# Softplus by one function of ScalarE, loops written out and 44 C products on VectorE, in a state space block with a feed-forward block

**Trace summary.** The page is one execution under the profiler, slowest core; times in us unless marked ns, Lnnn a source line. Parts: engine busy times, 40 slices in busy tenths (PEclk is TensorE's granted clock), DMA queues, the critical chain, the costliest instruction groups (busy, mean ns, idle before and its releaser), DMA issues. The chain is left out here.

```text
span 5344.5 us, 78097 instructions
## 1 busy us (share of the span) xinstructions
PE 4819.1 (90%) x21964; PEld 3313.7 (62%) x21964; DVE 4883.6 (91%) x4117; ACT 3542.1 (66%) x7757; POOL 3924.5 (73%) x1818
## 2 busy tenths in 40 slices
PE   8789898898988988889898898877999999999999
PEld 3455555555555555555555555555788888888888
DVE  7999999999999999999999999997788888888887
ACT  3777878778788787877877778765444444444442
POOL 5999999999999999999999999997222322223221
PEclk9899999999999999999999999988999999999999
DMA  7555565655555555555555555555001010110100
GB/s 249 173 187 186 179 197 175 190 190 173 192 177 194 190 172 192 179 188 183 185 190 175 192 184 180 184 167 185 27 31 33 29 35 29 31 33 29 35 29 28
DMA packets 402710, 745.76 MB, mean 140 GB/s; under 512 B 44083, under 2 KB 44211, under 8 KB 402198
## 3 DMA queue, kind: packets, MB, share of 16 engines
q1 hardware_dynamic: 401590, 738.08, 42.4%
q0 software_dynamic: 736, 3.41, 0.2%
HBM read 698.05 MB, written 43.26 MB: 139 GB/s over the span
## 5 line engine op out<-in xcount | busy, mean ns | idle before, releaser
L739 POOL TENSOR_TENSOR slot<-du,b_row 128x1024 f32<-128x1024 f32 x1024 | 2396.3, 2363 | 23.6 <-issue 15.5
L1119 DVE TENSOR_TENSOR_SCAN decays<-decays,state,slot 128x1024 f32<-128x1024 f32 x656 | 1539.0, 2346 | 59.1 <-ACT slot L970 58.3
L961 ACT ACTIVATE decays<-delta,rate 128x512 f32<-128x512 f32 x2048 | 1326.9, 679 | 23.8
L1250 PEld LDWEIGHTS y_ps<-ident,slot 128*128 128x128 f32 x8192 | 969.9, 146 | 336.5 <-issue 221.3
L1250 PE MATMUL y_ps<-ident,slot 128*128 128x128 f32 x8192 | 1058.2, 281 | 101.0 <-POOL slot L746 76.4
L1175 PE MATMUL work_ps<-h_t,win 128*128 128x512 f32 x2048 | 962.9, 614 | 83.9 <-ACT zs L839 34.7
L746 POOL TENSOR_TENSOR slot<-slot,c_row 128x1024 f32<-128x1024 f32 x368 | 868.6, 2360 | 131.6 <-ACT state L948 125.4
L1640 POOL TENSOR_TENSOR hq<-hid,qinv 128x1408 f32<-128x1408 f32 x63 | 163.3, 2593 | 1029.9 <-DVE qinv L1666 1029.9
L1119 DVE TENSOR_TENSOR_SCAN slot<-decays,state,slot 128x1024 f32<-128x1024 f32 x368 | 857.2, 2339 | 26.0 <-ACT slot L970 25.9
L1125 DVE TENSOR_TENSOR slot<-decays,c_row 128x1024 f32<-128x1024 f32 x656 | 801.9, 1222 | 54.5 <-DVE decays L1119 0.5
L1175 PEld LDWEIGHTS work_ps<-h_t,win 128*128 128x128 f32 x2048 | 385.9, 196 | 531.8 <-issue 431.2
(11 more groups left out here) (283 smaller groups left out, 7980.9 us busy)
## 6 DMA issues: line engine op xcount, KB each, us to landing
b_row<-b_c_rows SPq DMA_DIRECT2D x1024, 256.0 KB, 3.9
c_row<-b_c_rows SPq DMA_DIRECT2D x1024, 256.0 KB, 3.7
win<-in_w_in SPq DMA_DIRECT2D x256, 256.0 KB, 4.3
xt<-in_x SPq DMA_DIRECT2D x16, 1024.0 KB, 7.4
xr<-in_x SPq DMA_DIRECT2D x64, 256.0 KB, 4.1
x_after_mamba<-xr SPq DMA_DIRECT2D x64, 256.0 KB, 4.3
xa<-x_after_mamba SPq DMA_DIRECT2D x64, 256.0 KB, 2.8
xres<-x_after_mamba SPq DMA_DIRECT2D x64, 256.0 KB, 2.7
```

Of the source, the lines that this page charges most:

```text
L739: pool.tensor_tensor(slot[:, u % SLOTS, :, :], du[:, p % 2, :, :], two(b_row[:, u % BC_RING, :]), ALU.mult).then_inc(S["ub_ready"], 1)
L961: act.activation(decay[u % 2][:, i, :], delta[:, p % 2, i, :], ACT.Exp, scale=rate[:, 2 * p + i, n:n + 1]).then_inc(S["decay_ready"], 1)
L1119: dve.tensor_tensor_scan(d if u in DVE_C else h, d, h, state[:, 2 * p, n:n + 1], ALU.mult, ALU.add).then_inc(S["scan_done"], 1)
L1250: op = pe.matmul(y_ps[i][:, s, :], slot[:, u % SLOTS, i, s * P:(s + 1) * P], ident[:, :], is_transpose=True, start=False, stop=(n == N - 1 ...
```

**Starting point.**

- measured, median of 3 (lowest to highest): 5,346.54 us (5,343.88 to 5,351.52)
- the profiled execution's span: 5,344.5 us, 78,097 instructions
- 0 to 3,740 us: the state space block, with the rounding of the weights in its first chunk
- 1,000 to 2,000 us, busy: TensorE 887.04, VectorE 954.83, ScalarE 792.82, GpSimd 951.18 us; granted clock 0.97
- 2,000 to 3,000 us, busy: TensorE 888.20, VectorE 958.49, ScalarE 788.89, GpSimd 953.98 us; granted clock 0.98
- 3,740 to 5,345 us, busy: the feed-forward block: TensorE 1,576.22, VectorE 1,335.18, ScalarE 678.87, GpSimd 432.85 us of 1,605
- instruction DMA: 2.24 MB and 2.02 MB on two queues

**Reference program.**

```python
xz = x @ W_in.T
xc, z = jnp.split(xz, 2, axis=-1)               # 1024 channels each
xc = silu(causal_depthwise_conv(xc, W_conv))    # 4 taps
dbc = xc @ W_xproj.T                            # dt 32, B 16, C 16
delta = jax.nn.softplus(dlt @ W_dt.T + b_dt)
A = -jnp.exp(A_log)
deltaA = jnp.exp(delta[..., None] * A)
deltaBx = delta[..., None] * Bm[:, :, None, :] * xc[..., None]
h = dA * h + dBx                                # scan over the 8192 rows, 16 states
y = einsum(h, c) + xc * D
out = (y * silu(z)) @ W_out.T
...
x = x + ga * mamba(layernorm(x) * (1 + ca) + sa)
x = x + gb * ffn(layernorm(x) * (1 + cb) + sb)
```

**Patch.** ScalarE takes Softplus of a pair of blocks straight from the two work banks into delta, in four visits a chunk, and then asks for the table of exponentials again. Abs, Exp, the add and Ln on ScalarE and three operations on VectorE for each block are gone, with their buffer and semaphores. The two blocks of a pair lie in different banks. All positions and banks are laid out anew; VectorE has 44 of the 64 C products instead of 41. Both hardware loops are written out.

```diff
 BANK = {
...
-    ("d", 0): 1, ("d", 1): 1, ("d", 2): 1, ("d", 3): 1, ("d", 4): 1, ("d", 5): 1, ("d", 6): 1, ("d", 7): 1,
...
+    ("c", 0): 1, ("c", 1): 1, ("c", 2): 0, ("c", 3): 0, ("c", 4): 0, ("c", 5): 1, ("c", 6): 0, ("c", 7): 1, ("d", 0): 0,
+    ("d", 1): 1, ("d", 2): 0, ("d", 3): 1, ("d", 4): 0, ("d", 5): 1, ("d", 6): 0, ("d", 7): 1, ("h", 0): 1, ("h", 1): 1,
...
 PE_STEPS = {
-    0: [("d", 3, 0)], 2: [("y", 6, -1)], 3: [("z", 5, 0), ("y", 7, -1)], 6: [("o", (0, 0), -1)],
...
-    10: [("o", (1, 0), -1)], 11: [("o", (1, 1), -1), ("d", 4, 0)], 12: [("o", (1, 2), -1)], 13: [("o", (1, 3), -1)],
-    16: [("o", (2, 0), -1)], 17: [("o", (2, 1), -1)], 18: [("o", (2, 2), -1), ("d", 5, 0)], 19: [("o", (2, 3), -1)],
...
-    28: [("i", 1, 1), ("d", 6, 0)], 29: [("c", 0, 1)], 31: [("c", 1, 1)], 32: [("i", 2, 1)], 33: [("y", 1, 0)],
-    34: [("i", 3, 1)], 35: [("c", 2, 1), ("y", 2, 0)], 36: [("i", 4, 1), ("d", 7, 0)], 37: [("c", 3, 1)],
...
-    50: [("c", 7, 1), ("y", 4, 0)], 51: [("z", 0, 1), ("y", 5, 0)], 53: [("x", 0, 1)], 54: [("d", 0, 1), ("z", 1, 1)],
-    56: [("d", 1, 1), ("z", 2, 1)], 57: [("z", 3, 1)], 58: [("d", 2, 1)], 60: [("z", 4, 1)],
+    1: [("d", 3, 0)], 2: [("z", 5, 0), ("y", 6, -1), ("y", 7, -1)], 5: [("o", (0, 0), -1), ("z", 6, 0)],
+    6: [("o", (0, 1), -1)], 7: [("o", (0, 2), -1), ("o", (0, 3), -1)], 8: [("o", (1, 0), -1)],
+    9: [("z", 7, 0), ("o", (1, 1), -1)], 11: [("o", (1, 2), -1)], 12: [("o", (1, 3), -1)], 13: [("d", 4, 0)],
...
+    34: [("i", 3, 1)], 35: [("c", 2, 1), ("y", 2, 0)], 36: [("i", 4, 1)], 37: [("d", 6, 0), ("d", 7, 0)],
...
+    53: [("d", 0, 1)], 54: [("d", 1, 1)], 55: [("z", 1, 1)], 58: [("z", 2, 1)], 59: [("z", 3, 1)], 61: [("z", 4, 1)],
+    62: [("d", 2, 1)],
 }
 ACT_STEPS = {
-    0: [("sp_ln", 2, 0), ("xd", 0, 0)], 1: [("ln_sum", 0, 1), ("ln_sum", 1, 1), ("z_out", 4, 0)],
-    2: [("y_out", 6, -1)], 3: [("y_out", 7, -1)], 4: [("ln_sum", 2, 1), ("sp_exp", 3, 0)],
-    5: [("sp_ln", 3, 0), ("z_out", 5, 0)], 6: [("ln_sum", 3, 1)],
...
-    12: [("ln_apply", 0, 1), ("z_out", 7, 0)], 14: [("ln_apply", 1, 1)], 15: [("sp_exp", 4, 0), ("residual", 1, -1)],
-    17: [("ln_apply", 2, 1), ("sp_ln", 4, 0)], 18: [("y_out", 0, 0), ("y_out", 1, 0)], 19: [("sp_exp", 5, 0)],
-    20: [("sp_ln", 5, 0), ("residual", 2, -1)], 21: [("silu_z", 0, 0)], 22: [("ln_apply", 3, 1)],
...
-    31: [("conv_out", 0, 1), ("sp_exp", 6, 0)], 32: [("conv_out", 1, 1), ("sp_ln", 6, 0)], 33: [("xd", 5, 0)],
...
-    39: [("in_out", 4, 1), ("sp_exp", 7, 0)], 40: [("conv_out", 3, 1), ("sp_ln", 7, 0)],
...
-    56: [("x_out", 0, 1)], 57: [("sp_exp", 0, 1)], 58: [("sp_ln", 0, 1), ("z_out", 1, 1)],
-    60: [("sp_exp", 1, 1), ("z_out", 2, 1)], 61: [("sp_ln", 1, 1)], 62: [("xd", 1, 1)],
-    63: [("sp_exp", 2, 1), ("z_out", 3, 1), ("lead", 0, 1)],
+    0: [("z_out", 4, 0), ("ln_sum", 1, 1)], 1: [("xd", 1, 0)], 2: [("y_out", 6, -1)], 3: [("softplus", 1, 0)],
...
+    14: [("ln_apply", 0, 1), ("z_out", 7, 0)], 15: [("residual", 1, -1)], 16: [("softplus", 2, 0)],
...
+    37: [("conv_out", 2, 1), ("xd", 7, 0)], 38: [("in_out", 4, 1)], 39: [("softplus", 3, 0)],
...
+    56: [("x_out", 0, 1)], 57: [("softplus", 0, 1)], 58: [("xd", 0, 1)], 61: [("z_out", 1, 1), ("ln_sum", 0, 2)],
...
 DVE_STEPS = {
-    (0, 0): [("sp_diff", 2, 0)], (0, 1): [("sp_out", 2, 0)], (3, 0): [("gate", 6, -1)], (4, 0): [("sp_sum", 3, 0)],
-    (5, 1): [("sp_diff", 3, 0), ("gate", 7, -1)], (6, 1): [("sp_out", 3, 0)], (15, 1): [("sp_sum", 4, 0)],
-    (16, 1): [("sp_diff", 4, 0)], (17, 1): [("sp_out", 4, 0)], (18, 1): [("sp_sum", 5, 0)],
-    (19, 0): [("sp_diff", 5, 0)], (20, 0): [("sp_out", 5, 0)], (21, 1): [("gate", 0, 0)], (31, 0): [("sp_sum", 6, 0)],
-    (32, 0): [("sp_diff", 6, 0)], (32, 1): [("sp_out", 6, 0)], (33, 1): [("gate", 1, 0)], (37, 1): [("gate", 2, 0)],
-    (39, 1): [("sp_sum", 7, 0)], (41, 0): [("sp_diff", 7, 0)], (42, 1): [("sp_out", 7, 0)], (49, 0): [("gate", 3, 0)],
-    (51, 1): [("gate", 4, 0)], (53, 0): [("gate", 5, 0)], (56, 0): [("x_low", 0, 1)], (57, 1): [("sp_sum", 0, 1)],
-    (58, 0): [("sp_diff", 0, 1)], (58, 1): [("sp_out", 0, 1)], (60, 0): [("sp_sum", 1, 1)],
-    (61, 0): [("sp_diff", 1, 1)], (61, 1): [("sp_out", 1, 1)], (62, 1): [("sp_sum", 2, 1)],
+    (4, 0): [("gate", 6, -1)], (4, 1): [("gate", 7, -1)], (21, 0): [("gate", 0, 0)], (33, 0): [("gate", 1, 0)],
+    (37, 0): [("gate", 2, 0)], (50, 0): [("gate", 3, 0)], (51, 1): [("gate", 4, 0)], (52, 1): [("gate", 5, 0)],
+    (55, 1): [("x_low", 0, 1)],
 }
 POOL_STEPS = {
-    0: [("lead_mul", 0, 0)], 10: [("du", 1, 0)], 11: [("newton", 0, 1)], 16: [("lead_mul", 1, 0)], 23: [("du", 2, 0)],
-    26: [("lead_mul", 2, 0)], 44: [("du", 3, 0)], 47: [("lead_mul", 3, 0)], 63: [("du", 0, 1)],
+    0: [("lead_mul", 0, 0)], 5: [("du", 1, 0)], 9: [("newton", 0, 1)], 11: [("lead_mul", 1, 0)], 23: [("du", 2, 0)],
+    30: [("lead_mul", 2, 0)], 44: [("du", 3, 0)], 47: [("lead_mul", 3, 0)], 59: [("du", 0, 1)],
 }
...
 DVE_C = (
-    0, 1, 4, 6, 7, 8, 9, 10, 11, 13, 14, 16, 18, 20, 21, 22, 24, 25, 27, 28, 31, 32, 34, 35, 36, 39, 40, 42, 43, 44,
-    45, 47, 48, 50, 52, 53, 56, 57, 60, 61, 62,
+    0, 2, 3, 4, 6, 7, 9, 10, 11, 13, 15, 16, 18, 20, 21, 22, 24, 25, 27, 28, 30, 31, 33, 34, 36, 38, 39, 41, 42, 43, 44,
+    45, 47, 49, 50, 52, 53, 55, 56, 57, 59, 60, 61, 63,
 )
 
...
@@ -271,7 +262,6 @@
             xd = sb("xd", [P, 2, T])
             delta = sb("delta", [P, 2, 2, T])
             du = sb("du", [P, 2, 2, T])
-            sp_e = sb("sp_e", [P, T])
             slot = sb("slot", [P, SLOTS, 2, T])
...
@@ -553,12 +543,7 @@
 
             def all_chunks(eng, body):
 
-                for c in (-1, 0, 1):
-                    body(Chunk(None, c))
-                with eng.Fori(0, (CH - 4) // 2) as i:
-                    body(Chunk(i, 2))
-                    body(Chunk(i, 3))
-                for c in range(CH - 2, CH + 1):
+                for c in range(-1, CH + 1):
                     body(Chunk(None, c))
 
...
@@ -673,7 +658,8 @@
                     def du_of(p, c):
 
                         wait(pool, S["xc_ready"], c.at(1, 1))
-                        wait(pool, *piece_read("d", 2 * p + 1, c))
+                        for j in (2 * p, 2 * p + 1):
+                            wait(pool, *piece_read("d", j, c))
                         wait(pool, S["ub_ready"], c.at(UNITS, N * (p - 1)))
                         pool.tensor_tensor(du[:, p % 2, :, :], delta[:, p % 2, :, :], xc[c.parity][:, 2 * p:2 * p + 2, :],
                                            ALU.mult).then_inc(S["u_ready"], 1)
@@ -862,29 +848,16 @@
...
-                    def sp_exp(j, c):
-
-                        p, i = divmod(j, 2)
-                        v = work_ps[BANK["d", j]]
-                        wait(act, *piece_done("d", j, c))
-                        if j > 0:
-                            wait(act, *piece_read("d", j - 1, c))
-                        elif c.reg is not None or c.off > 0:
-                            wait(act, *piece_read("d", NB - 1, c.shift(-1)))
-                        act.activation(sp_e[:, :], v[:, :], ACT.Abs).then_inc(S["sp_chain"], 1)
-                        wait(act, S["sp_chain"], c.at(3 * NB, 3 * j + 1))
-                        act.activation(sp_e[:, :], sp_e[:, :], ACT.Exp, scale=-1.0).then_inc(S["sp_chain"], 1)
-                        wait(act, S["sp_chain"], c.at(3 * NB, 3 * j + 2))
+                    def softplus(p, c):
+
+                        for j in (2 * p, 2 * p + 1):
+                            wait(act, *piece_done("d", j, c))
                         wait(act, S["u_ready"], c.at(PAIRS, p - 1))
-                        act.activation(delta[:, p % 2, i, :], sp_e[:, :], ACT.Identity, bias=one[:, 0:1]).then_inc(S["sp_chain"], 1)
-
-                    def sp_ln(j, c):
-
-                        p, i = divmod(j, 2)
-                        v = work_ps[BANK["d", j]]
-                        wait(act, S["sp_chain"], c.at(3 * NB, 3 * j + 3))
-                        wait(act, S["sp_sum"], c.at(NB, j + 1))
-                        act.activation(v[:, :], delta[:, p % 2, i, :], ACT.Ln).then_inc(S["ln_done"], 1)
+                        wait(act, S["decay_ready"], c.at(2 * UNITS, 2 * N * (p - 1)))
+                        for i in range(2):
+                            b = BANK["d", 2 * p + i]
+                            act.activation(delta[:, p % 2, i, :], work_ps[b][:, :], ACT.Softplus).then_inc(bank_free[b], 1)
+                        act.preload_act_table_set("natural_log_exp_and_others")
 
...
@@ -950,7 +923,8 @@
                     def decays(u, c):
                         p, n = divmod(u, N)
                         if n == 0:
-                            wait(act, *piece_read("d", 2 * p + 1, c))
+                            for j in (2 * p, 2 * p + 1):
+                                wait(act, *piece_read("d", j, c))
                             wait(act, S["lead_cut"], c.at(PAIRS, p + 1))
                         v, cc = back(c, u - 2)
...
```

(91 more changed lines are left out.)

**Estimate beforehand.** The prediction took VectorE and GpSimd, both filling each of 16 chunks, as the bound. Its terms, -112 + 32 - 23 - 5 = -108 us, gave 5,238 us, between 5,190 and 5,300 us, with faster at 0.9.

**Outcome.** The kernel now needs 2.5% less time.

| | before | after |
|---|---|---|
| measured, median (lowest to highest) | 5,349.03 us (5,343.88 to 5,352.00) | 5,215.05 us (5,214.33 to 5,216.97) |
| ratio | | 0.9753, interval 0.9740 to 0.9767 |
| span of the profiled execution | 5,344.5 us | 5,213.5 us |

The kernel became faster by 134 us by the medians, 132 us by the ratio. The page of the changed kernel: span, busy times, and the two queues that fetch instructions.

A forecast was written before the change was run, and what follows sets the result against it.

The forecast's parts named there:

- Both engines fill the chunk: First 3,740 us, 16 chunks of 223 us: GpSimd holds 215 us a chunk, VectorE about 222 us by durations.
- The chunk falls by about 7 us, 112 us in all, if GpSimd keeps its idle time of 8 us: First 3,740 us: both engines come to about 208 to 210 us a chunk; 16 x 7 = 112 us less.
- ScalarE's visits cost 2 us a chunk, 32 us: Four visits a chunk each hold ScalarE 3.8 us in one piece; 2 us a chunk allowed, 32 us in all.
- The loops give 23 us in the first block and 5 us in the second: Written-out loops save six turns of 3.9 us GpSimd "issue", 23 us; the second half may give 5 us.
- The rival, that pairs of dt products hold both banks and TensorE's sums come late: State space block: TensorE stalls until ScalarE's visit, chunk grows 1 to 2 us, 5,370 us; slower was given 0.07.

**Why the prediction was right, and where its terms were off.**

The main cause of the 134 us: in the state space block VectorE and GpSimd were both full, and the change takes work from both. For a chunk of 512 rows VectorE's work went from 213.3 to 204.4 us and GpSimd's from 212.4 to 205.7, each with 9 to 11 us idle before and after, and the chunk from 223.0 to 214.8 us. Taking the work off isn't enough by itself: with the old positions and banks, VectorE relieved and the same number of products moved, the kernel took 5,292 to 5,352 us, with its loops in, and the changed one 5,215. By the ratios the 132 us come apart like this; the order is one of several, and the price of the loops is that in the kernel before, since putting them back into the changed kernel wasn't tried:

| step | ratio to the kernel before | us |
|---|---|---|
| both loops written out, in the kernel before | 0.9954 | -25 |
| changed kernel with 41 C products on VectorE: Softplus and the new layout on top | 0.9867 | -46 |
| changed kernel with 44: three products from GpSimd to VectorE | 0.9753 | -61 |

**Both engines fill the chunk: right.** The prediction read that from the durations and counts. With 44 products with C on VectorE instead of 41 and nothing else changed the kernel before took 5,404 us, 52 more by the medians and 59 by the ratio (5,406 us with another pick of units): VectorE kept 9.7 us of idle time, and the three products of 1.22 us are 59 us in 16 chunks. With Softplus' three VectorE operations shortened to 8 of 512 columns it took 5,278 us, 70 less: GpSimd then held 212.4 of 218.8 us a chunk. Neither limit alone explains the result: once VectorE was relieved, the chunk could shrink only to what GpSimd held.

**The chunk falls by about 7 us, 112 us in all, if GpSimd keeps its idle time of 8 us: the size is about right, the reason only in part.** The chunk fell by 8.2 us, of which the loops are 1.9 and in which the cost of the visits is contained. GpSimd's work fell by 6.7 us, about the three products of 2.36 us. Its idle time, 10.6 us by the busy times, ended at 9.0 us, but it had not stood still: with written-out loops it was 8.7, in the changed kernel with 41 products 6.4, and with 44 again 9.0. So the relief of VectorE gave a part by itself, which the prediction didn't name: at 41 products the changed kernel was 46 us below the written-out kernel before, and the three shortened operations alone gave 70 us. The product move gave 61 us, not 112: GpSimd's work fell by 7.1 us a chunk with it, and its idle time rose by 2.7. The prediction treated the idle time as a constant. It shrank on GpSimd when VectorE got room (10.6 to 6.4 us with the three operations shortened) and grew again when GpSimd got room itself; as the two wait for each other, neither keeps a fixed share.

**ScalarE's visits cost 2 us a chunk, 32 us: too much.** One visit is 1.28 us of load, two Softplus in 1.09 us and 1.28 us of load, 3.68 us in one piece; the prediction said 3.8, and its own four durations add up to 3.72. With Exp in its place and no loads the changed kernel took 5,199 us, 16 to 18 us less, 1 us a chunk; that is the price of the loads. What the two activations of a visit cost, beside the chain of four for each block that they replace, wasn't separated. VectorE's waits for ScalarE were 58.5 us in 2,700 us with the change, 67.3 before, but 49.1 in the kernel before with its loops written out, so the visits do hold scans back a little. Why so little isn't shown: there are twenty-four fewer activations a chunk, and the visits stand behind units whose scan and C product are both on VectorE, which would give ScalarE time in hand; that is read from the tables, and no visit was moved to test it. The Trainium skill, "ScalarE: Activation LUTs", section "What ACT_TABLE_LOAD costs", gives about 1283 ns for the load, and 1,283 ns is the mean of the loads here. It adds a drain of about 1380 ns for every switch; this trace differs, since the load at 1,558.92 us starts 0.02 us after the activation ahead of it ends, takes 1.28, and the next activation starts at 1,560.21 us.

**The loops give 23 us in the first block and 5 us in the second: the sum is right, the split isn't.** With both written out and nothing else the kernel before took 25 to 29 us less. The stretch behind the first block took 1,632 to 1,635 us in the seven kernels with loops and 1,621 to 1,625 us in the four without, 11 us less on average and twice the 5 us allowed; TensorE's weight loads stood there 29 times for 0.7 us. That leaves 14 to 18 us for the first block, where the prediction had 23, six turns of 3.9 us. It took GpSimd's "issue" waits of 3.75 to 4.10 us at four turns for the price of a turn; in the kernel with VectorE's three operations shortened the same waits were 2.07 to 2.24 us, so they depend on what the engines around have in hand. The Trainium skill, "Runtime: NRT & Kernel Launch", section "Instruction fetch mechanics", says that a taken branch to a page that isn't in the engine's window forces a fetch before execution goes on; the waits at the loop turns agree with it, though no run here tells the fetch from the branch itself.

**The rival, that pairs of dt products hold both banks and TensorE's sums come late: the wait came, the damage didn't.** TensorE stood 98.0 us in 2,000 us for delta, the output of softplus, in the changed kernel (65.3 + 16.4 + 16.3), 78.0 us before (62.2 + 15.8). These lines show it, first of the kernel before, then of the changed one with GpSimd's only long wait:

```profile
PE work_ps L1197 <- DVE delta L1024: 62.2, 32, 3.3
...
PE work_ps L1227 <- DVE delta L1024: 15.8, 9, 2.9
```

```profile
POOL slot L732 <- ACT state L921: 80.2, 67, 2.9
...
PE work_ps L1126 <- ACT delta L859: 65.3, 19, 5.0
...
PE work_ps L1135 <- ACT delta L859: 16.4, 9, 1.8
PE work_ps L1180 <- ACT delta L859: 16.3, 10, 1.6
```

GpSimd waits for no slot; its 80.2 us are for states of units that VectorE has yet to scan. So TensorE's stalls did not reach GpSimd, and without the table loads, where they were 46.5 us, the kernel gained only 16 to 18 us in all. That the positions gave the sums time in hand is the likely reason; it wasn't tested.

The terms come to -108 us where -132 (by the ratios) was measured. Without the loops' 25 us and with the loads' 17 put back, the work taken off the two engines gave about 124 us and not 112. So of the 24 us that the prediction missed, 15 are the visits, counted by their loads alone (17 us where it allowed 32), and 12 the work; the loops, with 25 for 28, take 3 off again.

**What stays open** is why the product move pays in the new layout only. In the old one, with VectorE relieved by the cut columns, three added units cost 15 or 31 us by the pick, and the changed kernel's own list of 44 cost 74 us, at 5,352 us. In the run that lost 31 us a part of the cause is seen: the product of one unit stands ahead of x_low, the piece of VectorE's work that feeds the dt products, TensorE waits 3.45 us for it with its sums behind, and GpSimd waits for slots. Another unit in its place took 16 us off, and still left 15. In the others both engines idle 13 to 18 us a chunk, waiting in turn for each other. So the positions and banks laid out anew, or Softplus with its shorter chain, or both, are needed for the 61 us; the new layout with the old softplus, which would tell them apart, wasn't run.

**What to carry to other kernels.**

Where two engines fill a stage, work taken from one gives only until the other is full; count both by stage, and read the idle time as something that the balance sets, not as a constant. Work moved onto a full engine costs what it weighs (52 to 59 us here). The same move paid 61 us after that engine had been relieved, but only where the places of the other in-order work fitted; with the old places it cost 15 to 74 us. So a list of units and a table of positions belong together, and neither can be judged by putting it into the other's kernel. Two loads of ScalarE's table at 1.28 us each in each of four visits cost 1 us a chunk here, 10.3 us of the engine's time for 1 us of the kernel's. And an idle time that is read before one instruction is what that engine waited there, not what its cause costs the kernel: the loop turns' 3.9 us on GpSimd were 2.1 us in another kernel with the same loops.

**What was not expected of the hardware.**

At four turns of the hardware loop in the kernel before GpSimd stood 3.75 to 4.10 us (15.5 us in all) and at five ScalarE 2.54 to 3.05 us where the next instruction waited for nothing else in the trace. It is no fixed price: with VectorE's softplus operations shortened GpSimd stood 2.07 to 2.24 us at five turns, and with three C products moved on top of that no such wait is left on GpSimd, though ScalarE still stood up to 3.1 us. In the feed-forward block TensorE's weight loads stood 0.7 us at each of 29 turns. Writing out both loops brought no new waits of that kind on GpSimd: in the changed kernel 2.88 and 1.33 MB of instructions were moved where 2.24 and 2.02 MB were before, and the executed instructions fell from 78,097 to 65,887. The scan into the decay buffer took 2.343 to 2.348 us in every kernel here, and GpSimd's B product 2.364 to 2.377 us, 2.377 in the changed kernel with 41 products, where GpSimd was busiest (97%): at most 0.6% in durations, however full the two engines were side by side.
